# GNN layer on one core: chunk 0 as native fp32 products, smaller pieces and reordered small work in the first chunks, last self term behind the last product

**Profile.** One profiled execution on the slowest core, in us unless ns is written; L12 is line 12 of the kernel. 1 busy time (PEld: TensorE's weight loads), 2 busy tenths in 40 slices (PEclk: granted clock), 3 DMA queues, 4 the chain that ended last, 5 costly groups with the idle time before them and its releaser, 6 DMA issues.

```text
span 732.7 us, 8329 instructions
## 1 busy us (share of the span) xinstructions
PE 726.3 (99%) x3185; PEld 597.9 (82%) x3185; DVE 671.1 (92%) x547; ACT 541.5 (74%) x386; POOL 57.5 (8%) x35
## 2 busy tenths in 40 slices
PE   8999999999999999999999999999999999999998
PEld 6778888888888888888888888888888888888886
DVE  7999999999999999998899998999999999999985
ACT  7788777887778788777777666677666776667663
POOL 0000000000000000001020220112202122021200
PEclk9999999999999999999999999999999999999999
DMA  9999999999999999998999999999999999999991
GB/s 372 418 420 420 404 405 414 376 411 413 368 420 388 407 398 392 379 394 323 422 420 391 402 384 393 382 378 410 371 392 385 381 399 378 386 412 380 370 384 47
DMA packets 42919, 281.82 MB, mean 385 GB/s; under 512 B 5280, under 2 KB 5792, under 8 KB 10112
## 3 DMA queue, kind: packets, MB, share of 16 engines
q1 hardware_dynamic: 41680, 277.37, 95.4%
q0 software_dynamic: 1200, 3.93, 1.3%
HBM read 277.02 MB, written 4.26 MB: 384 GB/s over the span
## 4 chain that ended last, share of the span: by engine, by line
PE 96%; DVE 1%; ACT 1%; DMA 1%; issue 0%; SPq 0%; ACTq 0%
PE bank L464 31%; PE bank L455 31%; PE bank L458 31%; DVE a_lo L319 1%; DMA raw<-adj_in 1%; ACT a_hi L235 1%; PE bank L492 0%; PE bank L475 0%; PE bank L494 0%; PE bank L477 0%; PE bank L493 0%; PE bank L476 0%; ACT a_hi L241 0%; DVE a_lo L328 0%; DVE strip_sb L447 0%
## 5 line engine op out<-in xcount | busy, mean ns | idle before, releaser
L319 DVE TENSOR_TENSOR a_lo<-raw,a_hi 128x2048 fp32r<-128x2048 f32 x254 | 584.2, 2314 | 46.3 <-PE bank L464 30.4
L241 ACT CAST a_hi<-raw 128x2048 fp32r<-128x2048 f32 x254 | 484.8, 1916 | 169.4 <-PE bank L464 132.4
L464 PE MATMUL bank<-a_lo,h_hi 128*128 128x512 f32 x1020 | 273.5, 390 | 0.6 <-DVE a_lo L319 0.6
L455 PE MATMUL bank<-a_hi,h_hi 128*128 128x512 f32 x1016 | 271.6, 389 | 0.0
L458 PE MATMUL bank<-a_hi,h_lo 128*128 128x512 f32 x1016 | 271.6, 389 | 0.0
L464 PEld LDWEIGHTS bank<-a_lo,h_hi 128*128 128x128 f32 x1020 | 190.8, 188 | 42.4 <-DVE a_lo L319 3.3
L458 PEld LDWEIGHTS bank<-a_hi,h_lo 128*128 128x128 f32 x1016 | 190.7, 188 | 39.6
L455 PEld LDWEIGHTS bank<-a_hi,h_hi 128*128 128x128 f32 x1016 | 190.7, 188 | 39.6
L221 POOL PARTITION_BROADCAST base<-base x16 | 48.8, 3052 | 448.5 <-DMA base<-norms 337.4
L249 ACT ACTIVATE h<-base,shift,rstd 128x128 f32<-128x128 f32 x64 | 26.6, 484 | 0.0
L228 POOL DMA_DIRECT2D out<-strip_sb x15 | 8.5, 568 | 199.3 <-DVE strip_sb L400 199.3
(11 more groups left out here) (52 smaller groups left out, 108.8 us busy)
## 6 DMA issues: line engine op xcount, KB each, us to landing
raw<-adj_in SPq DMA_DIRECT2D x256, 1024.0 KB, 7.4
strip_sb<-x_t_in SPq DMA_DIRECT2D x16, 256.0 KB, 7.1
out<-strip_sb POOLq DMA_DIRECT2D x15, 256.0 KB, 6.7
base<-x_in SPq DMA_DIRECT2D x6, 512.0 KB, 8.7
base<-x_in SPq DMA_DIRECT2D x4, 256.0 KB, 9.3
base<-norms SPq DMA_DIRECT2D x16, 4.0 KB
out<-strip_sb SPq DMA_DIRECT2D x2, 128.0 KB, 1.8
w<-w_t_in SPq DMA_DIRECT2D x2, 64.0 KB, 6.1
```

The costliest lines, as they stand in the source:

```text
L241: nc.scalar.copy(a_hi[:, c % HI, :], raw[:, c % RAW, :]).then_inc(hi_ready, 1)
L319: nc.vector.tensor_tensor(a_lo[:, c % LO, :], raw[:, c % RAW, :], a_hi[:, c % HI, :].bitcast(F32), ALU.subtract).then_inc(lo_ready, 1)
L455: nc.tensor.matmul(bank[:], h_hi[:, tile, :], a_hi[:, c % HI, n * BANK:(n + 1) * BANK], start=first, stop=False)
L464: mm = nc.tensor.matmul(bank[:], h_hi[:, tile, :], a_lo[:, c % LO, n * BANK:(n + 1) * BANK], start=False, stop=last)
```

**Old kernel.**

- median of 3 runs: 735.36 us (734.82 to 735.54)
- profiled execution: 734.65 us, span 732.7 us
- TensorE matmul (PE) busy: 726.3 us, 99% of the span
- VectorE (DVE) busy: 671.1 us, 92%
- ScalarE (ACT) busy: 541.5 us, 74%
- chain of waits: PE 96%, DVE 1%, ACT 1%, DMA 1%
- TensorE's granted clock: 1.00 throughout
- DMA: mean 385 GB/s; 417 to 422 GB/s from 10 to 60 us
- DVE split of a whole chunk, L319: 2314 ns mean, 254 times
- ACT cast of a whole chunk, L241: 1916 ns mean, 254 times
- ACT normalising of one tile of x, L249: 484 ns mean, 64 times

**Reference program.**

```python
h = maximum(layernorm(x, axis=-1), 0.0)          # x: (8192, 128) fp32, eps 1e-5
neigh = adj @ h                                  # adj: (8192, 8192) fp32
out = x + h @ W[:, :128].T + neigh @ W[:, 128:].T + b
```

**Modification.** Chunk 0 is no longer cast and subtracted. TensorE multiplies `h` and `raw` of it directly as fp32, four products of 512 columns. Chunks 1 to 10 are cast and subtracted in two halves with a semaphore count for each (`pieces`, `count`; before, that was so for chunks 0 and 1), and TensorE waits for each half by itself in the first and third rounds. The tables that place the gathering, inverting, normalising and the loads of `x` among the chunks are set anew; tiles 4 to 7 of `x` are one part instead of two; two gathers and the normalising of tiles 0 and 1 stand ahead of the chunk loop. The load of chunk 5 waits for the products of chunk 0, since there is no `a_lo` of it. The last self term moves from before the last chunk's products to behind them.

```diff
-GATHER = {1: (4, 6), 2: (6, 8), 6: (8, 10), 10: (10, 12), 14: (12, 14), 17: (14, 16)}
-GATHER.update({20 + 2 * n: (16 + 2 * n, 18 + 2 * n) for n in range(4)})
+GATHER = {7: (8, 9), 8: (9, 11), 9: (11, 12), 14: (12, 13), 15: (13, 14), 17: (14, 16)}
+GATHER.update({23: (16, 17), 24: (17, 18), 25: (18, 20), 26: (20, 22), 27: (22, 24)})
...
-INVERT_AT = {i: c + (2 if i < 4 else 1) for i, c in GATHERED.items()}
-X_AT = {3: 1, 6: 2, 12: 3, 18: 4} | {2 * BATCHES[i][0] - 21: i for i in range(5, len(BATCHES))}
-PARTS = [(0, 1), (1, 2), (2, 4), (4, 6), (6, 8)] + [(a, a + PER) for a in range(8, TILES, PER)]
+INVERT_AT = {1: 4, 2: 12, 3: 19, 4: 29} | {i: GATHERED[i] + 1 for i in range(5, len(BATCHES))}
+X_AT = {1: 1, 8: 2, 16: 3, 23: 4} | {2 * BATCHES[i][0] - 21: i for i in range(5, len(BATCHES))}
+PARTS = [(0, 1), (1, 2), (2, 4)] + [(a, a + PER) for a in range(4, TILES, PER)]
+NORMAL_AT = {t: 2 * a - 2 if a < 4 * PER and t < (a + b) // 2 else 2 * a - 1 for a, b in PARTS[2:] for t in range(a, b)}
...
-HALVED = 2
+HALVED = 11
+def pieces(c):
+    return ((0, 2), (2, 4)) if c < HALVED else ((0, 4),)
 def count(c):
-    return 2 * (c + 1) if c < HALVED else c + 1 + HALVED
+    return 2 * c if c < HALVED else c - 1 + HALVED
...
             def load_chunk(c):
-                if c >= RAW:
+                if c == RAW:
+                    sp.wait_ge(chunk_used, 1)
+                elif c > RAW:
                     sp.wait_ge(lo_ready, count(c - RAW))
...
@@ ScalarE
             root(0)
-            split_half(0)
-            normalise(0)
-            split_half(1)
-            split_half(2)
-            normalise(1)
-            split_half(3)
-            for c in range(HALVED, CHUNKS):
-                split_hi(c)
+            full_of(0)
+            high_of(0)
+            high_of(1)
+            full_of(1)
+            cast(1, 0, 2)
+            cast(1, 2, 4)
+            for c in range(2, CHUNKS):
+                for first, last in pieces(c):
+                    cast(c, first, last)
...
@@ VectorE
-            gather(*BATCHES[0])
+            gather(0, 4)
             add_eps(0)
             invert(0)
-            half_lo(0)
+            dve.wait_ge(x_loaded[1], 16)
+            gather(4, 5)
             normalised_lo(0)
-            half_lo(1)
-            half_lo(2)
+            gather(5, 6)
             normalised_lo(1)
-            half_lo(3)
-            for c in range(1, CHUNKS):
-                if c >= HALVED:
-                    split_lo(c)
+            low(1, 0, 2)
+            low(1, 2, 4)
+            gather(6, 8)
+            add_eps(1)
+            for c in range(2, CHUNKS):
+                for first, last in pieces(c):
+                    low(c, first, last)
...
@@ TensorE
-            def high(c, terms):
-                for n, (tile, bank, first, _) in enumerate(terms):
...
+            def products(c, terms):
+                for first, last in pieces(c):
+                    pe.wait_ge(hi_ready, count(c) - (last < PER))
+                    for n in range(first, last):
+                        tile, bank, start, _ = terms[n]
+                        nc.tensor.matmul(bank[:], h_hi[:, tile, :], a_hi[:, c % HI, n * BANK:(n + 1) * BANK],
+                                         start=start, stop=False)
...
+                for first, last in pieces(c):
+                    pe.wait_ge(lo_ready, count(c) - (last < PER))
+                    for n in range(first, last):
+                        tile, bank, _, stop = terms[n]
+                        mm = nc.tensor.matmul(bank[:], h_hi[:, tile, :], a_lo[:, c % LO, n * BANK:(n + 1) * BANK],
+                                              start=False, stop=stop)
                 mm.then_inc(chunk_used, 1)
...
+            pe.wait_ge(h_ready, 1)
+            pe.wait_ge(raw_loaded[0], loads(0))
+            for n in range(4):
+                mm = nc.tensor.matmul(psum[n][:], h[:, 0, :], raw[:, 0, n * BANK:(n + 1) * BANK], start=True, stop=False)
+            mm.then_inc(chunk_used, 1)
...
                 for q in range(GROUPS):
                     if c == finish_at(q) + 6:
                         if q < LAST:
                             self_term(q)
                             project(q)
-                        else:
-                            last_self_term()
+
+            last_self_term()
             for n in range(2):
                 half = slice(n * HALF, (n + 1) * HALF)
                 pe.wait_ge(half_sum_ready, n + 1)
```

More of the change, by code:

```diff
@@ L46 @@
 BATCHES = [(0, 4), (4, 8), (8, 12), (12, 16)] + [(a, a + 8) for a in range(16, TILES, 8)]
-GATHER = {1: (4, 6), 2: (6, 8), 6: (8, 10), 10: (10, 12), 14: (12, 14), 17: (14, 16)}
-GATHER.update({20 + 2 * n: (16 + 2 * n, 18 + 2 * n) for n in range(4)})
+GATHER = {7: (8, 9), 8: (9, 11), 9: (11, 12), 14: (12, 13), 15: (13, 14), 17: (14, 16)}
+GATHER.update({23: (16, 17), 24: (17, 18), 25: (18, 20), 26: (20, 22), 27: (22, 24)})
 for first in range(24, TILES, 8):
     GATHER.update({2 * first - 19 + 2 * n: (first + n, first + n + 1) for n in range(8)})
-GATHERED = {i: max(c for c, (a, b) in GATHER.items() if b <= BATCHES[i][1]) for i in range(1, len(BATCHES))}
-INVERT_AT = {i: c + (2 if i < 4 else 1) for i, c in GATHERED.items()}
-X_AT = {3: 1, 6: 2, 12: 3, 18: 4} | {2 * BATCHES[i][0] - 21: i for i in range(5, len(BATCHES))}
-PARTS = [(0, 1), (1, 2), (2, 4), (4, 6), (6, 8)] + [(a, a + PER) for a in range(8, TILES, PER)]
+GATHERED = {i: max(c for c, (a, b) in GATHER.items() if b <= BATCHES[i][1]) for i in range(2, len(BATCHES))}
+INVERT_AT = {1: 4, 2: 12, 3: 19, 4: 29} | {i: GATHERED[i] + 1 for i in range(5, len(BATCHES))}
+X_AT = {1: 1, 8: 2, 16: 3, 23: 4} | {2 * BATCHES[i][0] - 21: i for i in range(5, len(BATCHES))}
+PARTS = [(0, 1), (1, 2), (2, 4)] + [(a, a + PER) for a in range(4, TILES, PER)]
 AHEAD = 2 * PER
+NORMAL_AT = {t: 2 * a - 2 if a < 4 * PER and t < (a + b) // 2 else 2 * a - 1 for a, b in PARTS[2:] for t in range(a, b)}
 NORMS_AT = 122
 CONSTS_AT = 60
-HALVED = 2
+HALVED = 11
+def pieces(c):
+    return ((0, 2), (2, 4)) if c < HALVED else ((0, 4),)
 def count(c):
-    return 2 * (c + 1) if c < HALVED else c + 1 + HALVED
+    return 2 * c if c < HALVED else c - 1 + HALVED
 def loads(c):
@@ L231, in _, with cast @@
         def _(act):
[L232 to L237, removed]
+            def cast(c, first, last):
+                part = slice(first * BANK, last * BANK)
                 act.wait_ge(raw_loaded[c % RAW], loads(c))
@@ L240, in split_hi @@
                     act.wait_ge(chunk_used, c - HI + 1)
-                nc.scalar.copy(a_hi[:, c % HI, :], raw[:, c % RAW, :]).then_inc(hi_ready, 1)
+                nc.scalar.copy(a_hi[:, c % HI, part], raw[:, c % RAW, part]).then_inc(hi_ready, 1)
             def root(i):
@@ L250, in normal, with high_of, full_of, normalise @@
                                             scale=rstd[:, t:t + 1])
-            def normalise(k):
-                a, b = PARTS[k]
[L254 to L262, removed]
-                else:
-                    for t in range(a, b):
-                        mm = normal(h[:, t % AHEAD, :], t)
+            def high_of(t):
+                act.wait_ge(norm_ready, 1)
+                normal(h_hi[:, t, :], t).then_inc(h_hi_ready, 1)
+            def full_of(t):
+                act.wait_ge(norm_ready, 1)
+                normal(h[:, t, :], t).then_inc(h_ready, 1)
+            def normalise(t, k):
+                a, b = PARTS[k]
+                if t == a:
+                    act.wait_ge(norm_ready, 1 + [n for n, (first, last) in enumerate(BATCHES) if first <= a < last][0])
+                    if b > AHEAD:
+                        act.wait_ge(h_lo_ready, sum(last <= b - AHEAD for _, last in PARTS))
+                mm = normal(h[:, t % AHEAD, :], t)
+                if t == b - 1:
                     mm.then_inc(h_ready, 1)
                     act.wait_ge(h_ready, k + 1)
-                    nc.scalar.copy(h_hi[:, a:b, :], h[:, place, :]).then_inc(h_hi_ready, 1)
+                    nc.scalar.copy(h_hi[:, a:b, :], h[:, a % AHEAD:a % AHEAD + b - a, :]).then_inc(h_hi_ready, 1)
             def bring_sum(q):
@@ L294, in _ @@
                 for k, (a, b) in enumerate(PARTS):
-                    if k >= 2 and c == max(2, 2 * a - 2):
-                        normalise(k)
+                    for t in range(a, b):
+                        if c == NORMAL_AT.get(t):
+                            normalise(t, k)
                 if c == 80:
@@ L313, in _, with low @@
             nc.vector.memset(a_lo[:, 1, 0:BANK].bitcast(F32), 0.0).then_inc(zeros_ready, 1)
-            def split_lo(c):
-                dve.wait_ge(hi_ready, count(c))
-                if c >= LO:
-                    dve.wait_ge(chunk_used, c - LO + 1)
[L319 to L328, removed]
+            def low(c, first, last):
+                part = slice(first * BANK, last * BANK)
+                dve.wait_ge(hi_ready, count(c) - (last < PER))
+                if c == 1:
```

(40 more changed lines are left out.)

**Predicted.** TensorE was taken to set the time, nearly gapless from 7.50 us, so only start, early stalls and tail could give: 735.36 - 0.6 (front) - 0.6 (tail) = 734.1 us, range 733.2 to 735.2.

**After the run.** About level: a run takes 0.23% less time than it did.

Over ten runs each, the changed kernel took 732.96 us (732.68 to 733.95) and the kernel before 734.72 us (734.25 to 735.54): ratio 0.9977, 95% interval 0.9969 to 0.9985, 1.76 us or 0.23% faster. The three runs known at the prediction had given 735.36 for the kernel before. The profiled executions have spans of 732.7 us (before) and 730.9 us (changed).

The account below looks back on a forecast made before the run.

Parts of the forecast that it names:

- no change beyond 0.2%: Whole kernel: time within 0.2% of the kernel before, chance 0.57; faster by over 0.2% had 0.38.
- the front: Start and chunks 1 to 4: of 1.3 us won by chunk 5, 0.6 us is kept.
- the tail: End of kernel: last self term fills the wait for ScalarE's copy, delays last products about 0.1; 0.6 us saved.
- the slow case: Chunks 5 to 13: halved splits and tighter small work make VectorE late, 2 us new stalls, 736.9 us; slower had 0.05.
- chunk 5 starts 1.3 us earlier: Chunks 0 to 4: native products save 0.4 us, and pieces and reordered small work remove about 0.9 us of stalls.
- Its first half: Chunk 0: native products begin near 6.9 instead of 7.50, 512 columns take about 0.95, ending near 10.6: 0.4 us.
- 0.6 of it is kept through chunks 11 to 13: VectorE reaches chunks 11 to 13 about 0.6 us earlier against TensorE's need, so 0.6 of 1.3 us survives.
- VectorE's lack of slack at chunk 13: Chunk 13: subtraction ends at about 46.55 while TensorE wants it at 46.45, so not all the early gain survives.

Follow-up runs that it names:

- the tail alone: Kernel before with one edit, the last self term moved behind the last chunk's products: 733.94 us against 734.87, ratio 0.9989.
- the run on normalising: Changed kernel with ScalarE normalising the four tiles of a part in one go at chunk 2a-2, as before: 735.96 us, one execution.

**Why the prediction was wrong.**

The forecast was 734.1 us, in a range of 733.2 to 735.2, from 735.36, with "no change beyond 0.2%" as the likeliest case. Measured were 732.96 us and a ratio of 0.9977. The direction was right and the gain too small: 1.26 us forecast, 1.76 measured. The other 0.64 us of the miss is in the base: three runs gave 735.36, ten gave 734.72. From 734.72 the forecast's terms, 0.6 for the front and 0.6 for the tail, give 733.5, and the profiled executions show where the rest lies: the tail gave 0.77 instead of 0.6, and 0.44 us came from stalls at chunks 64, 65 and 132 of the kernel before, for which the sum had no term. The front's 0.6 was measured as 0.59, but came about in another way. (Two sums are slightly off as written: 735.36 - 1.2 is 734.16, and the slow case, 735.36 - 0.6 + 2, is 736.76 and not 736.9.)

**Main cause.** Two parts of the change make it faster. The self term behind the last product takes 0.72 us off TensorE's path and 0.05 off the end: with it alone in the kernel before, the time fell from 734.87 to 733.94 us. The new placement of the small work and of the loads of x removes stalls in chunks 9 to 16, 0.94 us before and 0.02 after; 0.59 us of lead is left at chunk 40, the rest being given back at chunks 28 and 30. Two kernels that differ only in this placement (native chunk 0, whole chunks from 2 on and the new tail in both) start chunk 40 at 119.06 us with the old one and at 118.33 with the new one. The two parts that look largest give nothing that lasts: with chunk 0 cast and split as before, the changed kernel took 732.98 us, and with native products and the new tail but the old placement, chunk 40 started at 119.06 us, against 119.00 before and 118.41 changed. The changed kernel with whole chunks instead of pieces started it at 118.33. Each was taken out by itself; a kernel with the new placement and neither of them was not run.

**The step "chunk 5 starts 1.3 us earlier" failed.** Its first half held: native products start at 6.83 us (forecast 6.9), and a product of 512 columns takes 0.89 us from start to start in the mean (the fourth starts at 9.51; forecast 0.95) against 0.227 in the reduced format. By the Trainium skill, page "FP8 and Floating Point Precision", section "TensorE Precision Notes", true FP32 takes four passes through the array; the trace agrees, 0.89 / 0.227 = 3.9. What failed is that the forecast never asked when chunk 1 is there. In the changed kernel a load of x stands ahead of it in the queue. It arrived at 9.96 us in that kernel's profile, at 9.27 to 9.65 in three more kernels with this order of loads and native products, and at 8.64 and 8.66 in two with the old order. In the profile of the changed kernel the DMA also moved only 293 GB/s from 5 to 6 us, against 393 before; whether that makes up the rest was not tested. TensorE waited 0.62 and 0.16 us for the cast, and chunk 5 was 0.13 us early (0.88 in the profile in which chunk 1 came at 9.27). With native products and the old order of loads, chunk 5 was 0.19 us early, as VectorE was then late at chunks 2 and 3 (stalls of 0.43 and 0.69 us).

**The step "0.6 of it is kept through chunks 11 to 13" got a near number by a wrong road.** It took the stalls of the kernel before to lie in chunks 1 to 4 alone, although the view of waits of the kernel before has a second wait for VectorE, 0.15 us at chunk 15, a third of the stall there, and names none of the others; and it looked on VectorE's lack of slack at chunk 13 as a limit to a lead won at the front. In fact the kernel before loses 0.94 us in chunks 9 to 16, in steps of up to 0.46 us. The subtraction of chunk 13 did start about as much earlier as forecast (0.53 us for 0.6), but the lead at chunk 18 was 1.11. The largest stall, at chunk 15, comes from ScalarE. These are its timeline, VectorE's and TensorE's of the kernel before:

```profile
46.08 1.65 ACT L249 ACTIVATE h<-base,shift,rstd 128x128 f32<-128x128 f32 x4
47.76 0.62 ACT L268 CAST h_hi<-h 128x512 fp32r<-128x512 f32 x1
48.29 5.52 ACT L241 CAST a_hi<-raw 128x2048 fp32r<-128x2048 f32 x3
```

```profile
50.23 2.29 DVE L319 TENSOR_TENSOR a_lo<-raw,a_hi 128x2048 fp32r<-128x2048 f32 x1 [0.74 <-ACT a_hi L241]
```

```profile
52.57 1.19 PE L464 MATMUL bank<-a_lo,h_hi 128*128 128x512 f32 x4 [0.15 <-DVE a_lo L319]
```

Four tiles are normalised in one go ahead of the cast of chunk 15, and VectorE idles 0.74 us for that cast. In the changed kernel two tiles stand before the cast and two behind it, and it starts at 46.32 instead of 48.29. With the four put back in one go, chunks 15 and 16 stalled by 0.75 us again. At chunks 11 to 13 the arrival of the chunks sets the pace: with the second to fourth later loads of x moved forward again, chunk 12 arrived 0.45 us later and chunks 11 to 13 stalled by 1.13 us. Chunk 5 of that kernel had started 0.75 us earlier than in the changed kernel, and its chunk 40 started at the same time. The kernels with the old placement start chunk 40 at 118.98 to 119.14 us and, leaving out the one whose normalising ran into VectorE's statistics, those with the new placement at 118.33 to 118.49, though chunk 5 starts anywhere between 21.92 and 23.18 us.

**What caps the lead is VectorE at chunk 30.** These rows are the subtractions of chunks 30 and 31 and the third round of chunk 30, first in the changed kernel, then in the kernel before:

```profile
90.54 4.49 DVE L336 TENSOR_TENSOR a_lo<-raw,a_hi 128x2048 fp32r<-128x2048 f32 x2
92.88 1.20 PE L478 MATMUL bank<-a_lo,h_hi 128*128 128x512 f32 x4
```

```profile
90.42 4.47 DVE L319 TENSOR_TENSOR a_lo<-raw,a_hi 128x2048 fp32r<-128x2048 f32 x2
93.61 1.07 PE L464 MATMUL bank<-a_lo,h_hi 128*128 128x512 f32 x4
```

One subtraction takes about 2.29 us, so in the changed kernel it ends at 92.83 and TensorE follows at once; before, TensorE came 0.9 us after its end. In the changed kernel VectorE shows no idle time from 70.17 us on, where it waited 1.10 us for the cast of chunk 23: its subtractions, the statistics of x and the inverting fill it. In the changed kernel and the three with its placement that kept their normalising (chunk 0 split, whole chunks, x loads forward) this subtraction starts at 90.35 to 90.62 us, though their chunk 5 starts anywhere between 21.92 and 22.91 us. So a lead beyond about 0.6 us over the kernel before is given back there. This is read from the traces; no run took work off VectorE between chunks 23 and 30.

**The tail was sized at 0.6 us and gave 0.77.** It was to delay the last native products by 0.1 us against their chunk. They were delayed by 0.09 (1.62 us behind the start of the last round instead of 1.53), but the addition that follows started 0.65 us after them instead of 0.74, so nothing was lost.

**A term was missing.** Of the 1.8 us between the two profiles, one execution of each kernel, 0.26 is a stall at chunk 132 of the kernel before. SyncE stores the norms, waits for them and issues no chunk load meanwhile; the DMA engines run empty, at 0 GB/s from 334 to 336 us in the changed kernel. In eight profiles this took 6.4 to 7.8 us, and the stalls grew with it, from none to 1.3 us. With chunk loads issued during the wait, the kernel with native products and old placement took 733.57 us instead of 734.72. By the Trainium skill, page "DMA: Bandwidth & Descriptors", section "Rules for kernel authors", a transfer is to be issued early and its semaphore waited on late; this run agrees, with 1.15 us. Whether the change shortens this wait, or its 6.42 us was the luck of one execution, the runs do not settle.

The other 0.18 us, at chunks 64 and 65 of the kernel before, goes back to ScalarE again. These are its timeline and VectorE's:

```profile
174.61 1.92 ACT L241 CAST a_hi<-raw 128x2048 fp32r<-128x2048 f32 x1 [1.36 <-DMA raw<-adj_in]
176.44 1.65 ACT L249 ACTIVATE h<-base,shift,rstd 128x128 f32<-128x128 f32 x4
178.12 0.62 ACT L268 CAST h_hi<-h 128x512 fp32r<-128x512 f32 x1
178.64 5.53 ACT L241 CAST a_hi<-raw 128x2048 fp32r<-128x2048 f32 x3
```

```profile
180.58 2.29 DVE L319 TENSOR_TENSOR a_lo<-raw,a_hi 128x2048 fp32r<-128x2048 f32 x1 [1.45 <-ACT a_hi L241]
```

Chunk 62 arrives late, four tiles are normalised behind its cast, and VectorE idles 1.45 us for the cast of chunk 63. With the tail alone the cast of chunk 62 starts at 173.79 and there is no stall. In the changed kernel these four tiles stand behind the cast of chunk 63.

What stays open is which entries of the placement make the lead that is still 0.6 us at chunk 40. The loads of x alone do not (chunk 40 at 118.43 with them moved forward), and the run on normalising could not tell, as its edit also touched later tiles.

**What to carry to other kernels.**

Where engines and DMA are all near full, make a ledger of the steps between equal pieces of work: here it showed stalls of up to 0.46 us that busy shares and the view of waits leave out or show in part, and it told early leads that are lost again from those that last. Ask of every saved microsecond at the front whether the data behind it has arrived; a later place where the chain of arrival, cast and subtraction is tight (here chunks 11 to 13 and chunk 30) levels what was won before it. Break long small work in two around the operation that the critical engine waits for, and do not let the engine that issues the bulk loads wait for a round trip.

**What was not expected of the hardware.**

A store of two small arrays and the wait for it took 6.4 to 7.8 us here, issued behind chunk loads that were still under way. Executions with the same first loads differed in the arrival of chunk 1: 9.96 us in the changed kernel, 9.27 us with only later loads of x moved.
